# A convolution with attention over layers: the pooled rows move from VectorE to GpSimd and ScalarE, and the blending shares are divided anew

## The edit

The weighted product of the pooled rows and its sum were one VectorE instruction in `make_factors`. Now GpSimd multiplies weights and pooled rows once the exponentials are there (`form_pooled`), and ScalarE scales the product by the reciprocal of the sum of exponentials and accumulates it (`sum_pooled`), near the end of the same slot. The layers concerned are 1 to 6. `give_heads` drops the slot length of 7.3 us: it begins with half of a task's steps in each share and moves single steps while that evens out the estimated work of VectorE in the two slots.

```diff
 def give_heads():
+    blending = [t for t in TASKS if t.blends]
...
-            busy[t.n + (4 if t.leads else 2)] += 0.75 + (STEP_US * t.layer if t.leads else 0)
-    for t in TASKS:
-        if t.blends:
-            t.head = max(min(2, t.layer), min(t.layer, int((SLOT_US - busy[t.n + 2]) / STEP_US)))
-            busy[t.n + 2] += STEP_US * t.head
-            busy[t.n + 3] += STEP_US * (t.layer - t.head)
+            busy[t.n + (4 if t.leads else 2)] += ATTEND_US + (STEP_US * t.layer if t.leads else 0)
+    for t in blending:
+        t.head = max(fewest(t), t.layer // 2)      # fewest: 2 in the last layer, else 1
+        busy[t.n + 2] += STEP_US * t.head
+        busy[t.n + 3] += STEP_US * (t.layer - t.head)
+    moved = True
+    while moved:
+        moved = False
+        for t in blending:
+            for d in (-1, 1):
+                more = STEP_US * d
+                if fewest(t) <= t.head + d <= t.layer and (busy[t.n + 2] - busy[t.n + 3] + more) * more < -1e-6:
+                    t.head += d
+                    busy[t.n + 2] += more
+                    busy[t.n + 3] -= more
+                    moved = True
...
         def exponentials(t):                                     # ScalarE
             act.wait_ge(max_ready, t.attending + 1)
+            some(act, pooled_formed, sum(u.layer < L - 1 for u in ATTENDING[:max(0, t.attending - 1)]))
...
+        def sum_pooled(t):                                       # ScalarE
+            l, b = t.layer, t.attending % 2
+            act.wait_ge(pooled_formed, t.pooled)
+            act.wait_ge(link, t.links + 1)
+            nc.scalar.activation(pooled_terms[:, b, 0:l + 1], pooled_terms[:, b, 0:l + 1], ACT.Copy,
+                                 scale=inv_sum[:, b, :], accum_out=state[:, t.image, 1, l:l + 1]).then_inc(
+                pooled_ready, 1)
...
             if QUADS.get(slot + 1):                              # ScalarE's step
                 joint_copies(QUADS[slot + 1])
             if near is not None:
                 form_edges(near)
+            if lead4 and pools(lead4):
+                sum_pooled(lead4)
+            if behind and pools(behind):
+                sum_pooled(behind)
...
-            if l == L - 1:                                       # VectorE, make_factors
-                return
-            nc.vector.scalar_tensor_tensor(pooled_terms[:, b, 0:l + 1], weights[:, b, 0:l + 1], inv_sum[:, b, :],
-                                           state[:, t.image, 1, 0:l + 1], ALU.mult, ALU.mult,
-                                           accum_out=state[:, t.image, 1, l:l + 1]).then_inc(pooled_ready, 1)
...
+        def form_pooled(t):                                      # GpSimd
+            l, b = t.layer, t.attending % 2
+            some(pool, pooled_ready, t.pooled - 2)
+            pool.wait_ge(exp_ready, t.attending + 1)
+            pool.wait_ge(query_ready, t.number + 1)
+            if t.leads:
+                pool.wait_ge(upd_done, l)
+            else:
+                pool.wait_ge(joint_done, t.quad.index + 1)
+            nc.gpsimd.tensor_tensor(pooled_terms[:, b, 0:l + 1], weights[:, b, 0:l + 1],
+                                    state[:, t.image, 1, 0:l + 1], ALU.mult).then_inc(pooled_formed, 1)
...
+            if behind and pools(behind) and slot > SCRATCH_FREE:   # GpSimd's step
+                form_pooled(behind)
             if follows:
                 gated(near)
                 rest(near, 0, first_rest)
             if quad:
                 joint_end(quad)
+            if behind and pools(behind) and slot <= SCRATCH_FREE:
+                form_pooled(behind)
```

More of the change, by code:

```diff
@@ L27 @@
 PAIRS = 3
-SLOT_US = 7.3
 W_RING = 2
 STEP_US = 1.04
+ATTEND_US = 0.52
 def can_finish(done, free):
@@ L145, in give_rows, with fewest @@
             free.append((gone + 2, t.row, (t,)))
+def fewest(t):
+    return 2 if t.layer == L - 1 else 1
 def give_heads():
     busy = [0] * (SLOTS + 8)
+    blending = [t for t in TASKS if t.blends]
     for t in TASKS:
-        busy[t.n - 1] += 0.9 if t.direct else 0.0
-        busy[t.n - (1 if t.late else 2)] += 1.0
-        busy[t.n + 1] += 0.6
+        busy[t.n + 1] += 0.57
+        busy[t.n - 1] += 0.91 if t.direct else 0.0
+        busy[t.n - (1 if t.late else 2)] += 1.1
         if t.layer:
-            busy[t.n + (4 if t.leads else 2)] += 0.75 + (STEP_US * t.layer if t.leads else 0)
-    for t in TASKS:
-        if t.blends:
-            t.head = max(min(2, t.layer), min(t.layer, int((SLOT_US - busy[t.n + 2]) / STEP_US)))
-            busy[t.n + 2] += STEP_US * t.head
-            busy[t.n + 3] += STEP_US * (t.layer - t.head)
+            busy[t.n + (4 if t.leads else 2)] += ATTEND_US + (STEP_US * t.layer if t.leads else 0)
[14 more added lines that the diff above has]
+                    moved = True
 def give_pairs():
@@ L336, in conv_seq_kernel @@
         link = sem("link")
+        pooled_formed = sem("pooled_formed")
         pooled_ready = sem("pooled_ready")
@@ L444, in follower, with pools @@
             return t if t is not None and not t.leads else None
+        def pools(t):
+            return 0 < t.layer < L - 1
         def round_in(slot):
@@ L913, in step @@
                 lead, lead3, behind = leader(slot, 2), leader(slot, 3), follower(slot, 2)
+                lead4 = leader(slot, 4)
                 updates = lead3 is not None and lead3.layer > 0
@@ L1230, in step @@
                 quad, lead, lead3 = QUADS.get(slot), leader(slot, 2), leader(slot, 3)
+                lead4, behind = leader(slot, 4), follower(slot, 2)
+                if lead4 and pools(lead4):
+                    form_pooled(lead4)
                 cur, near = AT.get(slot), AT.get(slot + 1)
```

## The program it belongs to

```
x = relu(conv3x3(x, conv_w[l]) + conv_b[l])
seq = x.mean((-2, -1));  ht, ct = dsu(seq, ht, ct)
if l:
    k = k * dsu(k, hx, cx)[0]                      # hx, cx: the state of image 0
    v = v * dsu(v.mean((-2, -1)), hx, cx)[0][..., None, None]
q = x.mean((-2, -1))
w = softmax(q . k / sqrt(128))                     # over the l earlier entries
x = x + sum_t w[t] * v[t]
k, v = concat(k, q), concat(v, x)
```

## Baseline

| | |
|---|---|
| median of 3 runs | 2050.81 us (2050.33 to 2053.22) |
| profiled execution | 2054.97 us, span 2053.2 us |
| TensorE busy | 1923.1 us, 94% |
| VectorE busy | 1708.1 us, 83% |
| ScalarE busy | 1175.1 us, 57% |
| GpSimd busy | 987.6 us, 48% |

### Its profile

One profiled execution on the slowest core, in us unless ns is written; L12 is line 12 of the kernel. 1 busy time (PEld: TensorE's weight loads), 2 busy tenths in 40 slices (PEclk: granted clock), 3 DMA queues, 4 the chain that ended last, 5 costly groups with the idle time before them and its releaser, 6 DMA issues.

```text
span 2053.2 us, 33489 instructions
## 1 busy us (share of the span) xinstructions
PE 1923.1 (94%) x9947; PEld 1656.1 (81%) x9947; DVE 1708.1 (83%) x3155; ACT 1175.1 (57%) x3523; POOL 987.6 (48%) x1554
## 2 busy tenths in 40 slices
PE   7998987889999999999999999999999999999985
PEld 6787776768888878888888888888888888887864
DVE  5566677797787888888888888988888887898998
ACT  4565554455656555656566666666665666665552
POOL 3343543444455545444545555455545554555442
PEclk9999998899999999999999999999999999999998
DMA  6543332344444444444444444444444454444332
GB/s 190 154 140 101 94 89 65 84 110 126 114 125 109 126 111 112 122 126 114 123 118 125 125 126 127 132 125 123 119 119 126 124 134 117 111 115 112 97 97 67
DMA packets 86436, 239.81 MB, mean 117 GB/s; under 512 B 10410, under 2 KB 43252, under 8 KB 86260
## 3 DMA queue, kind: packets, MB, share of 16 engines
q1 hardware_dynamic: 49396, 186.28, 28.5%
q0 software_dynamic: 36864, 51.40, 15.0%
HBM read 168.70 MB, written 17.56 MB: 91 GB/s over the span
## 4 chain that ended last, share of the span: by engine, by line
PE 71%; DVE 23%; issue 3%; ACT 2%; POOL 1%; DMA 1%; DVEq 0%; ACTq 0%; SPq 0%; POOLq 0%
PE banks L573 67%; DVE hist_all L1072 13%; DVE banks L1072 2%; DVE end_terms L1032 2%; DVE banks L1005 2%; PE banks L679 1%; PE banks L624 1%; DVE mid_terms L1025 1%; DVE mid_terms L1026 1%; DVE factors L1055 1%; PE banks L667 1%; DMA x_in<-in_x 1%; POOL mid_lo L1204 0%; DVE pooled_terms L1059 0%; PE banks L651 0%
## 5 line engine op out<-in xcount | busy, mean ns | idle before, releaser
L1204 POOL TENSOR_TENSOR mid_lo<-mid_terms,mid_hi 128x392 fp32r<-128x392 f32 x512 | 541.3, 1073 | 382.8 <-DVE factors L1055 269.0
L573 PE MATMUL banks<-mid_hi,w_hi 128*128 128x378 f32 (+1 forms) x1536 | 555.6, 362 | 61.3 <-DVE hist_all L1072 47.6
L573 PE MATMUL banks<-end_terms,end_weight 128*128 128x378 f32 (+1 forms) x1536 | 562.2, 503 | 23.6 <-DVE banks L1005 23.6
L573 PE MATMUL banks<-mid_lo,w_hi 128*128 128x378 f32 (+1 forms) x1536 | 523.0, 340 | 0.0
L573 PE MATMUL banks<-mid_hi,w_lo 128*128 128x378 f32 (+1 forms) x1536 | 522.5, 340 | 0.0
L1226 POOL DMA_DIRECT2D end_lo<-end_terms x256 | 227.8, 890 | 588.8 <-ACT end_lo L879 577.7
L1072 DVE SCALAR_TENSOR_TENSOR hist_all<-hist_all,factors 128x784 f32<-128x784 f32 x429 | 459.4, 1071 | 5.6
L573 PEld LDWEIGHTS banks<-end_terms,end_weight 128*128 128x128 f32 x1536 | 291.2, 196 | 169.6 <-issue 39.0
L897 ACT ACTIVATE banks<-banks,conv_bias 128x784 f32<-128x784 f32 x217 | 192.5, 887 | 369.8 <-PE banks L573 369.5
L573 PE MATMUL banks<-end_hi,end_weight 128*128 128x378 f32 (+1 forms) x1536 | 387.7, 388 | 0.0
L573 PEld LDWEIGHTS banks<-mid_hi,w_hi 128*128 128x128 f32 x1536 | 293.9, 191 | 79.9 <-DVE hist_all L1072 61.9
(11 more groups left out here) (97 smaller groups left out, 2040.4 us busy)
## 6 DMA issues: line engine op xcount, KB each, us to landing
end_weight<-end_weights SPq DMA_DIRECT2D x256, 576.0 KB, 3.7
end_lo<-end_terms POOLq DMA_DIRECT2D x256, 196.0 KB, 3.0
x_in<-in_x SPq DMA_DIRECT2D x32, 392.0 KB, 3.6
out<-hist_all SPq DMA_DIRECT2D x32, 392.0 KB, 5.0
hist_all<-in_L_conv_conv_w SPq DMA_DIRECT2D x8, 576.0 KB, 4.6
end_weights<-hist_all SPq DMA_DIRECT2D x8, 576.0 KB, 3.1
hist_all<-in_L_conv_ih_w SPq DMA_DIRECT2D x1, 48.0 KB
hist_all<-in_L_conv_hh_w SPq DMA_DIRECT2D x1, 48.0 KB
```

Source lines behind the costliest of these rows:

```text
L573: mm = nc.tensor.matmul(bank[:, o0 * HALF:o1 * HALF], w[:, (3 * m if m < 2 else 0) + row, :], (terms if m == 3 else terms[:, m % 2])[:, (o ...
L1204: nc.gpsimd.tensor_tensor(mid_lo[t.n % 2][:, m, :], mid_terms[t.n % 2][:, m, :], mid_hi[t.n % 2][:, m, :].bitcast(f32), ALU.subtract).then ...
```

## Forecast, written ahead of the run

The prediction took TensorE to bound the kernel from about slot 80 to the last images, with VectorE relief paying only ahead of that. It summed 2050.8 + 56 - 17 = 2090 us and forecast 2088 us, range 2056 to 2112.

## Timing with the edit

The edit cost 3.3% of the run time.

The changed kernel takes 2120.7 us (2118.74 to 2121.06, four runs) against 2051.82 us for the kernel before in the same comparison: ratio 1.0334, 95% interval 1.0316 to 1.0352, slower by 69 us.

A forecast was written before the change was run, and what follows sets the result against it.

The forecast's parts named there:

- the pooled sum stands last in ScalarE's slot: ScalarE's slot end: the sum, behind joint copies and edges, keeps TensorE's joint matmuls waiting; slower given 0.83.
- The length of a wait, 2.2 us: Joint matmuls opening a quad's slot: TensorE, ready at 1217.08, would be released by ScalarE's sum at 1219.25.
- The number of waits: Quads whose fourth task reads a row pooled one slot earlier: 24 in TensorE's 1300 us, perhaps two more elsewhere.
- The rhythm of one quad in two: Layer order 5, 2, 7, 4, 1, 6, 3, 0 over eight slots: one quad in two hit, once in about 55 us.
- The slot of 6.87 us: Slot length used to count waits: eight slots of 6.87 us make about 55 us between hits.
- The cost of a wait: TensorE's stalls at the joint matmuls: 2.2 us each, 52 us where TensorE bounds plus 4 us elsewhere.
- the waits counted, 56 us: TensorE's stalls for the pooled sum: 52 us in the TensorE-bound stretch, 4 us elsewhere paid in full, all added.
- A gain of 10 to 30 us, likeliest 17: Stretches ahead of the TensorE-bound one: VectorE relieved of 0.22 us per call and evened shares save 10 to 30 us.
- GpSimd's product is hidden: GpSimd's product of weights and pooled rows sits ahead of a wait for the factors, so should be hidden.
- the forecast's own sum of 2090 us: Whole kernel: 2050.8 us before, plus 56 us of waits, minus 17 us of gain.

## Looking back

### Why the prediction had the side right and the size wrong

It forecast 2088 us, from 2056 to 2112; the kernel took 2120.7 us. The main cause of the loss is that TensorE waits for the pooled sum, which ScalarE now forms behind its copies and edges: with the sum put ahead of them the kernel took 2040.95 us. Of the 80 us between the two, about 39 are TensorE standing still and about 41 are matmuls at half the clock behind the waits. The forecast had the first part and left out the second.

- **That the changed kernel is slower because the pooled sum stands last in ScalarE's slot: right, and the main cause.** TensorE waited for the sum 29 times, 60.3 us in all. With the sum put ahead of the relu (from slot 24 on) and nothing else changed, the kernel took 2040.95 us, 80 us less; with the pooled rows moved and the old shares kept it took 2133.94 us.
- **The length of a wait, 2.2 us: right.** It was 2.14 us in the quad shown and 2.08 us in the mean.
- **The number of waits, 24 in the 1300 us that TensorE bounds and two elsewhere: nearly right in total (29), by luck in part.** The rhythm of one quad in two was read from one stretch. It holds from 1000 to 1750 us, with 12 waits. Ahead of that there were 14, among them eight of the nine quads from 527 to 797 us, and after it only 3. The slot of 6.87 us that the count used is in no row: in the kernel before, joint matmuls eight slots apart started at 1159.3 and 1217.1 us, 7.2 us for a slot, which gives 22 in 1300 us and not 24.
- **The cost of a wait was taken as its own length, 56 us for all: this step failed.** The term put the slower clock behind the idle at nothing. In the quad shown TensorE idled 2.14 us, and its granted clock was 0.57 over the next 4 us. With the same late sum but the wait filled with useless matmuls the clock stayed at 1.00 at that kind of quad and the kernel took 2079.69 us: the clock costs 41 us. The mean clock, which mixes the two levels 1.2 and 2.4 GHz, says the same: 0.973 before and 0.954 after, that is 2 x (1 - 0.973) x 2053.2 = 111 us and 195 us at 1.2 GHz; 84 us more, of which half is lost, 42 us. The Trainium skill ("TensorE: Matmul & The Clock Gate", section "Terms") puts the penalty at about the throttled time times one minus the share of pulses that pass. By that rule it is 42 us here too, and the trace agrees with 40.5 us more of busy time for the same matmuls.
- **That the waits counted, 56 us, would all be paid: too high.** From 1000 to 1750 us the waits were 25.7 us, and TensorE's idle time rose by 24.6 us (4.5 to 29.1): paid in full. In the rest of the run there were 34.6 us of waits, and with the sum put early TensorE's idle time over the whole run is 38 us less, so some 14 us of those 34.6 were paid (an estimate). In kernel time, the kernel with the filled waits took 39 us more than the one with the early sum (2079.69 - 2040.95), less than the 56 us forecast. So one term was 17 us too high, and the one left out was 41 us.
- **A gain of 10 to 30 us, likeliest 17, from less and better spread VectorE work: right in size, but all of it comes from the shares.** With the new shares alone the kernel took 2035.54 us, 17 us less than before; TensorE's wait for the blending fell from 47.6 to 18.3 us, and its idle time as a whole by 17 us. That the likeliest value was met to the microsecond is luck: nothing in the forecast works it out. With the product also off VectorE, in a place where nobody waits for it, the kernel took 2040.95 us. The 0.22 us on VectorE (with an accumulator read of 0.08 us) became 0.52 us on GpSimd and, on ScalarE, 0.28 us and an accumulator read of 0.19 us that overlaps it, 0.37 us together.
- **That GpSimd's product is hidden: right.** In the quad shown it started 6.1 us before ScalarE's sum did, and in the whole run ScalarE waited for it once, 0.8 us.

The measured sum: 2051.8 - 11 (the change with an early sum, 2040.95 us) + 39 (idle) + 41 (clock) = 2121 us. Its terms are differences between kernels in a row, so it closes by construction; what backs the split is the 40.5 us of added busy time. Beside the forecast's own sum of 2090 us (it then gave 2088, 2 us less, and nothing hangs on that): the idle cost 17 us less, the gain was 6 us smaller, the kernel before was 1 us slower, and the clock, put at nothing, cost 41 us.

Two things stay open. Why the early sum falls 5 us short of the shares alone was not isolated, and the intervals of the two overlap. Why five of the 29 waits, such as the one of 2.14 us that ended at 1378.3 us, were not followed by a lower clock was not tested either.

### What to carry to other kernels

Before an operation moves to an engine with time to spare, look at who reads its result first and at what stands ahead of it in the new engine's program order: 0.37 us of work on an engine that is 58% busy cost 80 us, because it stood behind 2 us of copies and edges that could as well come after it. And where TensorE bounds a kernel, a wait of some 2 us costs more than its length: here 1.4 us of slower matmuls came, in the mean, with each wait of 2.1 us. A wait that can't be removed may be filled; with useless matmuls that gave back 41 us here. Filling it with work that is due anyway was not tried.

### What the runs showed of the hardware that had not been expected

A gap of 2.14 us in an otherwise unbroken row of matmuls was enough for TensorE's clock to fall from 2.4 to 1.2 GHz (a granted clock of 0.57 in the 4 us behind it), and matmuls of 378 columns took 0.52 instead of 0.34 us until it rose again. It is no certain effect: the clock was at 1.00 ahead of all 29 waits of 1.4 to 2.4 us and fell behind 24 of them, while a wait of 2.14 us that ended at 1378.3 left it at 1.00. Filled with matmuls whose result is thrown away, the same gap left the clock at 1.00, and the kernel became 41 us faster by doing more work.

GpSimd needs 0.52 us in the median for a product of 128 x 2 to 128 x 7 elements, where VectorE needed 0.22 us, and 0.08 us to read its accumulator, for the product, the scaling and the sum together.
